# A gated graph network on one core: the first rows loaded, scaled, turned and split by halves, with a new order of the first weights

**Profile.** One profiled execution on the slowest core, in us unless ns is written; L12 is line 12 of the kernel. 1 busy time (PEld: TensorE's weight loads), 2 busy tenths in 40 slices (PEclk: granted clock), 3 DMA queues, 4 the chain that ended last, 5 costly groups with the idle time before them and its releaser, 6 DMA issues.

```text
span 285.1 us, 5138 instructions
## 1 busy us (share of the span) xinstructions
PE 272.2 (95%) x1437; PEld 227.0 (80%) x1437; DVE 211.3 (74%) x463; ACT 192.6 (68%) x345; POOL 154.5 (54%) x130
## 2 busy tenths in 40 slices
PE   7895998999999999999999999999999999999991
PEld 7683686888888888888888888888888888888880
DVE  3968876695977877886987877788667775665575
ACT  3673885867668686867678686866877747656632
POOL 2533547365274858466464857465745756543530
PEclk9999999999999999999999999999999999999996
DMA  8392051405025163534527163533416064220023
GB/s 214 90 219 79 1 127 57 113 0 140 10 68 121 42 107 110 94 90 96 124 64 156 40 108 113 88 97 84 66 51 98 37 110 80 32 37 2 2 39 109
DMA packets 104740, 23.65 MB, mean 83 GB/s; under 512 B 83984, under 2 KB 103056, under 8 KB 104720
## 3 DMA queue, kind: packets, MB, share of 16 engines
q1 hardware_dynamic: 103920, 23.02, 37.3%
q10 hardware_dynamic: 800, 0.39, 0.5%
HBM read 15.80 MB, written 7.60 MB: 82 GB/s over the span
## 4 chain that ended last, share of the span: by engine, by line
PE 81%; DVE 7%; DMA 3%; issue 3%; ACT 3%; POOL 1%; SPq 1%; DVEq 0%; ACTq 0%; POOLq 0%
PE ps_g L903 14%; PE ps_r L910 7%; PE ps_r L912 7%; PE ps_r L911 7%; PE ps_z L912 7%; PE ps_z L910 7%; PE ps_z L911 7%; PE ps_t L855 5%; PE ps_hn L910 4%; PE ps_in L910 3%; PE ps_hn L912 3%; PE ps_in L911 3%; PE ps_in L912 3%; PE ps_hn L911 3%; DMA x_all<-in_x_dram 1%
## 5 line engine op out<-in xcount | busy, mean ns | idle before, releaser
L393 POOL TENSOR_TENSOR zd<-z,zd 128x512 f32<-128x512 f32 x47 | 60.1, 1279 | 48.4 <-DVE zd L719 48.1
L706 DVE SCALAR_TENSOR_TENSOR rh<-ps_hn,bh,r 128x512 f32<-128x512 f32 x48 | 36.0, 751 | 47.9 <-ACT r L529 43.4
L399 POOL TENSOR_TENSOR h_lo<-h,h_hi 128x512 fp32r<-128x512 f32 x30 | 38.9, 1297 | 44.5 <-ACT h_hi L569 44.5
L554 ACT ACTIVATE ps_n<-rh,bi 128x512 f32<-128x512 f32 x47 | 32.5, 692 | 16.0 <-DVE rh L712 16.0
L569 ACT CAST h_hi<-h 128x512 fp32r<-128x512 f32 x30 | 18.6, 622 | 34.2 <-DVE h L725 34.1
L529 ACT ACTIVATE r<-ps_r,b_rz 128x512 f32<-128x512 f32 x48 | 32.9, 686 | 10.1 <-PE ps_r L912 9.9
L719 DVE TENSOR_TENSOR zd<-h,ps_n 128x512 f32<-128x512 f32 x46 | 31.5, 684 | 10.2 <-ACT ps_n L554 7.7
L903 PEld LDWEIGHTS ps_g<-mask_all,nat 128*128 128x128 f32 x256 | 33.0, 191 | 5.3 <-ACT nat L505 3.1
L903 PE MATMUL ps_g<-mask_all,nat 128*128 128x128 f32 (+1 forms) x256 | 34.2, 276 | 1.0 <-ACT nat L505 1.0
L697 DVE TENSOR_TENSOR g_lo<-ps_g,g_hi 128x512 fp32r<-128x512 f32 x48 | 33.0, 689 | 1.9 <-ACT g_hi L523 1.7
L523 ACT CAST g_hi<-ps_g 128x512 fp32r<-128x512 f32 x48 | 28.1, 585 | 8.2 <-PE ps_g L903 8.2
(11 more groups left out here) (117 smaller groups left out, 631.4 us busy)
## 6 DMA issues: line engine op xcount, KB each, us to landing
x_all<-in_x_dram SPq DMA_DIRECT2D x16, 256.0 KB, 3.0
adj_raw<-in_adj_dram SPq DMA_DIRECT2D x16, 256.0 KB, 3.3
x_squares<-in_x_dram SPq DMA_DIRECT2D x52, 64.0 KB, 2.3
bounce<-relu_squares SPq DMA_DIRECT2D x13, 256.0 KB, 2.0
h<-bounce SPq DMA_DIRECT2D x52, 64.0 KB, 2.6
out_dram<-x_squares SPq DMA_DIRECT2D x52, 64.0 KB, 2.0
out_dram<-out_rows SPq DMA_DIRECT2D x2, 256.0 KB, 2.5
out_dram<-relu_nat SPq DMA_DIRECT2D x1, 256.0 KB, 2.6
```

What stands on the lines that cost most here:

```text
L393: pool.tensor_tensor(zd[st.ring][:, :], z_sb[st.ring][:, :], zd[st.ring][:, :], ALU.mult) \
L399: pool.tensor_tensor(h_lo[st.l + 1][st.parity][:, :], state(st.l + 1, st)[:, :], h_hi[st.l + 1][st.parity][:, :].bitcast(f32), ALU.subtract) \
L554: act.activation(ps_n[st.n % 2][:, :], rh[st.ring][:, :], ACT.Tanh, bias=bi[:, 2:3]).then_inc(n_done[st.l], 1)
L706: dve.scalar_tensor_tensor(out=rh[st.ring][:, :], in0=ps_hn[:, :], scalar=bh[:, 2:3], in1=r_sb[st.ring][:, :], op0=ALU.add, op1=ALU.mult). ...
```

**Timings so far.**

| | before |
|---|---|
| median of three runs | 288.04 us |
| profiled execution | 286.88 us |
| its span in the trace | 285.1 us |
| TensorE busy (matmul) | 272.2 us, 95% |
| TensorE weight load | 227.0 us, 80% |
| VectorE busy | 211.3 us, 74% |
| ScalarE busy | 192.6 us, 68% |
| GpSimd busy | 154.5 us, 54% |
| TensorE busy, 0 to 10 us | 7.61 us |
| TensorE busy, 10 to 20 us | 9.97 us |
| TensorE busy, 20 to 30 us | 6.67 us |

**Task.**

```
h = relu(layernorm(x))                       # x: 64 graphs x 128 nodes x 128 features
A = (adj != 0)                               # 64 x 128 x 128
for i in range(3):
    m = einsum('bnd,de->bne', h, weight[i])
    aggr = einsum('bst,bsd->btd', A, m)
    gi, gh = aggr @ w_ih.T + b_ih, h @ w_hh.T + b_hh
    r = sigmoid(i_r + h_r); z = sigmoid(i_z + h_z); n = tanh(i_n + r * h_n)
    h = (1 - z) * n + z * h
out = x + h
```

**Patch.** The first group's rows are loaded as two halves, one on the sync queue and one on ScalarE's, ahead of the weights, and `w_ih` is now loaded, turned and copied before `w_hh`. TensorE makes layer 0's `v` before it turns the first rows, and runs five filling matmuls at the start in place of eight. The first rows are scaled, turned (into `ps_t` and `ps_n[0]`), and split into high and low parts in halves; their mask comes after the scaling. The statistics of group 1 move behind the first low part, and its mean behind `v_lo` of layer 0. TensorE waits for the first state's copy before layers 1 and 2 of `v`, and the state's product for the first update gate moves ahead of group 1's transposes.

```diff
@@ the sync queue @@
-            load_x(0, 0)
+            sp.dma_start(x_all[:, HALVES[0]].rearrange("n (b d) -> n b d", d=D), x_v[:, 0:PER // 2, :]).then_inc(first_loaded, 16)
             sp.dma_start(w_nat[:, :, :], weight.rearrange("l d e -> d l e")).then_inc(w_loaded, 16)
             load_adj(0, 0)
@@ ScalarE @@
+            act.dma_start(x_all[:, HALVES[1]].rearrange("n (b d) -> n b d", d=D), x_v[:, PER // 2:PER, :]).then_inc(x_loaded[0], 16)
+            act.dma_start(wih_nat[:, :, :], w_ih.rearrange("(c p) e -> p c e", p=P)).then_inc(wih_loaded, 16)
             act.dma_start(whh_nat[:, :, :], w_hh.rearrange("(c p) e -> p c e", p=P)).then_inc(whh_loaded, 16)
-            act.dma_start(wih_nat[:, :, :], w_ih.rearrange("(c p) e -> p c e", p=P)).then_inc(wih_loaded, 16)
...
-            act.wait_ge(whhT_made, 1)
-            act.copy(whh_hi[:, :], ps_whhT[:, 0:3 * P]).then_inc(weights_hi, 1)
             act.wait_ge(wT_made, 1)
             act.copy(wT[:, :, :].rearrange("p l d -> p (l d)"), ps_wT[:, 0:L * P]).then_inc(wT_ready, 1)
             act.wait_ge(wihT_made, 1)
             act.copy(wihT[:, :], ps_wihT[:, 0:3 * P]).then_inc(wihT_ready, 1)
+            act.wait_ge(whhT_made, 1)
+            act.copy(whh_hi[:, :], ps_whhT[:, 0:3 * P]).then_inc(weights_hi, 1)
...
+            def take_first():
+                for bank, cols, made, ready in zip(FIRST_BANKS, HALVES, (first_turned, transposed[0]), (first_hi, h_hi_done[0])):
+                    act.wait_ge(made, 1)
+                    act.copy(h_hi[0][0][:, cols], bank[:, cols]).then_inc(ready, 1)
...
+            def very_first_state():
+                act.wait_ge(h_lo_done[0], 1)
+                for bank, cols in zip(FIRST_BANKS, HALVES):
+                    ins = act.copy(h[0][0][:, cols], bank[:, cols])
+                ins.then_inc(h0_done, 1)
...
                 if s == 0:
-                    for st in prepared(s, it, "transpose", "own"):
-                        take_transposed(st)
+                    take_first()
...
                     v_part_hi(0)
                     centre(EARLY[1])
-                    first_state(EARLY[0])
+                    very_first_state()
@@ VectorE @@
             def row_statistics(st):
+                if st.n == 0:
+                    dve.wait_ge(first_loaded, 16)
                 dve.wait_ge(x_loaded[st.parity], 16 * (st.pair + 1))
...
+            def scale_first():
+                dve.wait_ge(centred, 1)
+                dve.wait_ge(rstd_done, 1)
+                for k, cols in enumerate(HALVES):
+                    rows = relu_nat[0][:, cols].rearrange("n (b d) -> n b d", d=D)
+                    factor = rstd[0][:, k * PER // 2:(k + 1) * PER // 2].unsqueeze(2).broadcast_to([P, PER // 2, D])
+                    dve.tensor_tensor(rows, rows, factor, ALU.mult).then_inc((first_rows, relu_done)[k], 1)
...
+            def very_first_lo():
+                for bank, cols, ready in zip(FIRST_BANKS, HALVES, (first_hi, h_hi_done[0])):
+                    dve.wait_ge(ready, 1)
+                    ins = dve.tensor_tensor(h_lo[0][0][:, cols], bank[:, cols], h_hi[0][0][:, cols].bitcast(f32), ALU.subtract)
+                ins.then_inc(h_lo_done[0], 1)
...
             centre(EARLY[0])
+            scale_first()
             mask(EARLY[0])
-            scale(EARLY[0])
             dve.wait_ge(weights_hi, 1)
             dve.tensor_tensor(whh_lo[:, :], ps_whhT[:, 0:3 * P], whh_hi[:, :].bitcast(f32), ALU.subtract) \
                 .then_inc(weights_lo, 1)
-            row_statistics(EARLY[1])
...
-                first_states_lo("own")
                 if s == 0:
-                    aggregate_statistics(EARLY[1])
-                    negate_mean(EARLY[1])
+                    very_first_lo()
+                    row_statistics(EARLY[1])
+                else:
+                    first_states_lo("own")
...
                 if s == 0:
                     v_part_lo(0)
+                    aggregate_statistics(EARLY[1])
+                    negate_mean(EARLY[1])
@@ TensorE @@
+            def transpose_first():
+                for bank, cols, ready, made in zip(FIRST_BANKS, HALVES, (first_rows, relu_done), (first_turned, transposed[0])):
+                    pe.wait_ge(ready, 1)
+                    for b in range(cols.start, cols.stop, P):
+                        ins = pe.transpose(bank[:, b:b + P], relu_nat[0][:, b:b + P], ident[:, :])
+                    ins.then_inc(made, 1)
...
                 for ps, cols in zip(Z_BANKS, HALVES) if st.n == FINAL.n else [(ps_z, slice(0, COLS))]:
-                    state_part(st, ps, 1, False, cols=cols)
+                    if st.n:
+                        state_part(st, ps, 1, False, cols=cols)
...
-            keep_busy(8)
-            pe.wait_ge(whh_loaded, 16)
-            for c in range(3):
-                ins = pe.transpose(ps_whhT[:, c * P:(c + 1) * P], whh_nat[:, c, :], ident[:, :])
-            ins.then_inc(whhT_made, 1)
+            keep_busy(5)
...
             ins.then_inc(wihT_made, 1)
+            pe.wait_ge(whh_loaded, 16)
+            for c in range(3):
+                ins = pe.transpose(ps_whhT[:, c * P:(c + 1) * P], whh_nat[:, c, :], ident[:, :])
+            ins.then_inc(whhT_made, 1)
...
-                transposes("own")
                 if s == 0:
+                    make_v(0)
+                    transpose_first()
                     aggregates("own")
-                    make_v(0)
                     pe.wait_ge(weights_lo, 1)
+                else:
+                    transposes("own")
...
                     input_candidate(EARLY[0])
+                    pe.wait_ge(h0_done, 1)
                     make_v(1)
                     make_v(2)
+                    state_part(EARLY[0], ps_z, 1, False)
                     transposes("early")
```

More of the change, by code:

```diff
@@ L146, in gnn_residual_kernel @@
         ps_whhT, ps_wihT, ps_wT, ps_v = ps_hn, ps_r, ps_in, [ps_z, ps_n[0], ps_n[1]]
-        x_loaded = [sem(f"x_loaded{p}") for p in range(2)]
+        first_loaded, x_loaded = sem("first_loaded"), [sem(f"x_loaded{p}") for p in range(2)]
         adj_loaded = [sem(f"adj_loaded{p}") for p in range(2)]
@@ L164, in gnn_residual_kernel @@
         mean_negated, shift_done = sem("mean_negated"), sem("shift_done")
+        first_rows, first_turned, first_hi = sem("first_rows"), sem("first_turned"), sem("first_hi")
         centred, relu_done, h0_done = sem("centred"), sem("relu_done"), sem("h0_done")
@@ L265, in gnn_residual_kernel @@
         HALVES = [slice(k * COLS // 2, (k + 1) * COLS // 2) for k in range(2)]
+        FIRST_BANKS = [ps_t, ps_n[0]]
         Z_BANKS, OUT_BANKS = [ps_z, ps_g], [ps_hn, ps_in]
```

**Effect.** Run time went up by 1.2%.

The kernel after takes 291.61 us (median of six runs, 290.72 to 292.04) against 287.54 us before (median of six, 286.86 to 288.06): 1.0125 times the time, with an interval of 1.0104 to 1.0145, or about 3.6 us more. That ratio is the one on record; the two medians alone differ by 4.07 us (1.0142). The profiled execution took 291.85 us, its span in the trace is 290.1 us.

A forecast was written before the change was run, and what follows sets the result against it. TensorE was taken to bound steady work, and an in-order relay between engines the first 30 us. The terms 0.9 - 0.5 + 0.7 gave 1.1 us later: 289.0 us, 8 times in 10 between 287.0 and 290.2.

The forecast's parts named there:

- The rows land 0.5 us sooner: Loading of the first rows: halves on two queues ahead of all weights take an estimated 0.5 us off the 3.59 us load.
- near 11.6 less the load's gain: End of layer 0's v_lo: with the mask late and the mean's 0.70 us moved away, near 11.6 us less 0.5.
- the load's gain: The 0.5 us, an estimate, that the first rows' load was to gain; it entered the sum as -0.5.
- The weight product leaves TensorE's path behind the first aggregation, 0.65 us: Opening on TensorE: layer 0's weight product no longer stands behind the first aggregation, removing about 0.65 us.
- The mean comes behind v_lo, so the first state and the weight products come later, 0.9 us without the load's gain: Second group's mean ready near 12.15 and first state near 14.2, each less 0.5; the two weight products start 0.4 us later.
- The update gate's matmuls cost 0.7 us ahead of the second group's transposes: Three state matmuls of 0.23 us each go ahead of those transposes, delaying the next high part by 0.7 us.
- The sum of these, 1.1 us: Whole kernel: 0.9 - 0.5 + 0.7 = 1.1 us later than before.
- Nothing before 30 us absorbs a delay: Opening up to 30 us: nothing seen there that absorbs the 1.1 us delay.

**Why the prediction was wrong.**

The prediction was 289.0 us, 1.1 us later than before; measured were 291.61 us, about 3.6 us later and above the predicted range, which ended at 290.2.

**Main cause.** The new order of loads and weights, meant to bring the first rows forward, with its five filling matmuls (matmuls on the identity whose result nobody uses) in place of eight, cost about 2.5 of the 3.6 us. With the loads, the order of the weights' transposes and the eight filling matmuls put back, and all the rest of the change kept, the time fell from 1.0125 to 1.0038 of the time before. Two things act in them, and neither was in the prediction.

1. **TensorE ran at half its rate for longer.** In the kernel before it had work without a break from 1.52 us to the end of the weights' transposes. With five filling matmuls it waited for `w` (0.80 us) and for `w_hh` (1.93 us), and the weight product behind the waits took 1.49 us (0.81 before) and the aggregation 1.91 (1.06 before) in one profile, 1.08 in another. With ten more filling matmuls, and nothing else, the kernel took 1.0082 of the time before, beside 1.0123 without them.
2. **w_hh is late, and work that doesn't need it stands behind it.** It is now the third transfer of ScalarE's queue, issued at 1.80 us, and TensorE began to turn it at 8.39 and 7.37 in two profiles against 5.10 before. The weight product and the first rows, scaled by 7.17, stood behind a wait that only the product of the state with `w_hh` needed. This wait is on the chain of the profile; what it costs by itself is not isolated. Turned behind the first rows, with no filling, `w_hh` won nothing at `v_lo` (14.07 us). With six more filling matmuls as well, `v_lo` ended at 11.95 us instead of 14.12 and the kernel took 1.0045, against 1.0082 with ten fillers and `w_hh` ahead of the rows; but four fillers fewer, about 1.3 us of work, could give that difference too.

The Trainium skill says of the clock in "TensorE: Matmul & The Clock Gate", Part 1: "the default state is throttled, and activity releases the throttle." The durations agree: the same weight product took 0.81 us behind ten more filling matmuls and 1.49 without them.

**Point by point.**

- *The rows land 0.5 us sooner.* Right, and small: 0.49 to 0.82 us in seven profiles with these loads. **This is the step that failed**, in what it was taken to be worth: the end of the low part of layer 0's weight product (`v_lo`) was put at "near 11.6 less the load's gain". It ended at 14.12 and 13.93 us, 3.0 and 2.8 us later than that 11.1. The load's gain was booked as a gain of the whole opening, while the transfer that was pushed back, the TensorE work behind it and the filling matmuls that were taken out stood in the sum at nothing. The diff showed all three.
- *The weight product leaves TensorE's path behind the first aggregation, 0.65 us.* This gain was named but not put in the sum. The product did move, but it ran at half rate behind the wait for `w_hh`, 1.28 us on the chain.
- *The mean comes behind v_lo, so the first state and the weight products come later, 0.9 us without the load's gain.* Right in mechanism and nearly in size. From the end of `v_lo` to the weight products it took 1.62 us before and 2.44 to 2.46 in all eight profiles with this order, 0.83 more. That they started 0.40 us later with the old loads, as the forecast had it with the load's gain, is luck: there was no such gain, and TensorE happened to be fast early in that profile. With TensorE as slow there as before they started 1.14 us later.
- *The update gate's matmuls cost 0.7 us ahead of the second group's transposes.* Right in the trace: with them put back, the stretch from the weight products to the second group's high part shrank from 2.73 to 2.03 us. In the time it is not shown: that kernel took 1.0048, with them moved it took 1.0038, and the intervals overlap.
- *The sum of these, 1.1 us.* With the old loads 1.0038 was measured, which is 1.1 us too, but this doesn't confirm the sum: that kernel has no load's gain, so the forecast's terms give 0.9 + 0.7 = 1.6 us for it. The trace has 0.83 + 0.80 = 1.63 us behind `v_lo`, and the interval reaches from 0.5 to 1.7 us.
- *Nothing before 30 us absorbs a delay.* Right: the delay of 4.0 us at 19.29 was still 4.0 us at 31.80.

**Left open.** The parts don't add up: the loads, the weights' order and the fillers alone, in the kernel before, cost 1.3 us (1.0046), the rest of the change alone 1.1, together 3.6. No run shows why; in the kernel before the rows are turned ahead of the weight product, so less may stand behind `w_hh`. No run has the new loads with eight filling matmuls and nothing else, or the old ones with five, so how the 2.5 us divide between loads and fillers is open. With `w_hh` turned last but no filling, the profile of the kernel is as late as that of the change (`v_lo` at 14.07), yet its ratio of 1.0084 is better; four executions on one chip don't settle it. How much of `w_hh`'s lateness is the second group's prefetch is not settled either: holding the prefetch gave 6.78 us and 1.0064, but the same loads without it also landed once by 6.80. The Trainium skill, "DMA: Bandwidth & Descriptors", section "Issuing engines are not separate DMA queues", says that transfers from all issuing engines run on the same 16 DMA engines and interleave; by that the prefetch would slow `w_hh`, and the runs lean that way without showing it.

**What to carry to other kernels.**

When a load is brought forward, follow the one that it pushes back: find the first instruction that waits for it, and all that stands behind that instruction on an in-order engine. Put the wait for the latest load behind all work that doesn't need it. Filling matmuls are part of the schedule: when the loads that end them move, the gaps have to be filled anew, or the first useful matmuls can run at half rate, as they did here (1.49 us for a product that took 0.81). And when a part of the change is undone and the time agrees with the forecast, count the forecast's terms for that kernel anew before calling it right.

**What the runs showed of the hardware.**

**The granted clock's column did not show the slow start.** In all runs the stretch view gives 1.00 there. In the second profile of the kernel after, where the aggregation took 1.91 us:

```profile
9.00:11.00 2.00, 2.00 (x9) 1.65 (x8) 0.95 (x3) 0.74 (x2) 0.00 (x0) 1.00 0.87 258
11.00:13.00 2.00, 2.00 (x11) 1.82 (x10) 1.28 (x6) 0.85 (x2) 0.00 (x0) 1.00 0.00 1
```

That it is the level of 1.2 GHz follows from a later stretch of the run with `w_hh` turned last. There the column does say 0.50, and the same shapes take the same times, 1.91 us for an aggregation and 0.63 for 512 columns. Its stretches, and then its TensorE timeline:

```profile
30.00:32.00 2.00, 0.79 (x5) 0.79 (x5) 2.00 (x5) 0.81 (x2) 0.12 (x1) 0.60 0.01 2
32.00:34.00 2.00, 2.00 (x7) 1.61 (x6) 1.97 (x11) 1.56 (x3) 1.17 (x1) 0.50 0.03 8
34.00:36.00 2.00, 2.00 (x10) 1.81 (x9) 0.93 (x3) 1.55 (x3) 1.21 (x1) 0.50 0.00 0
```

```profile
32.55 0.63 PE L953 MATMUL ps_r<-h_lo,whh_hi 128*128 128x512 f32 x1
...
34.69 1.91 PE L945 MATMUL ps_g<-mask_all,nat 128*128 128x128 f32 x8
```

In an opening, then, durations of one shape tell the rate, and the column doesn't.

**When TensorE becomes fast varies from execution to execution.** Behind the same eight filling matmuls and with `w_hh` loaded first, three transposes took 0.49 us at 4.94 in one profile and 0.85 at 5.10 and 5.11 in two others. The two profiles of the kernel after differ in the same way, 1.08 and 1.91 us for the aggregation. A marker of a single profile can be off by 0.7 us for this alone.

**The clock also fell in mid-kernel, in some executions.** It read 0.50 for a few microseconds between 28 and 37 us in six of the ten profiles, the one of the kernel after among them, behind two waits of TensorE of 1.5 and 1.4 us, with 1 us of work between them (28.87 and 31.26 us end them in the kernel after, where TensorE was busy for 0.74 of the 2 us from 30 us on). All ten profiles have these two waits; in four of them, that of the kernel before among them (0.77 of 2 us, 26 to 28 us), 1.00 follows. In the kernel after this cost about 0.1 us: the delay against the kernel before was 4.0 us at 31.24 and 4.1 at 37.75. In the run with `w_hh` turned last it lasted longer, and the next high part came 7.38 us behind the last one instead of 6.43.

**Landing times vary by a microsecond and more.** With the same transfers in the same order, `w_hh` took 6.6 us from issue to landing in one profile and 5.0 to 5.8 in five others, and 3.7 to 3.9 us where it was issued first. The round trip through memory near 40 us moved the end of a single profile by about 1 us in the same way.
